# First attention stage: rounded probabilities transposed by TensorE instead of by DMA, and the projections moved to the end of a unit

### Which function is being tuned?

```python
initial = hidden_states[:, :CTX_LEN]          # CTX_LEN = 256
remaining = hidden_states[:, CTX_LEN:]
comp = jax.nn.relu(initial @ W1 + b1) @ W2 + b2
comp = comp.reshape(B, POOL_OUT, CTX_LEN // POOL_OUT, D).mean(axis=2)   # POOL_OUT = 64
remaining_out = _cross_attn(remaining, comp, Wq, Wk, Wv, Wo)   # 16 heads of 16
initial_out = _causal_self_attn(initial, Wq, Wk, Wv, Wo)
return jnp.concatenate([initial_out, remaining_out], axis=1)
# x = layernorm(x + this); the router's logits x @ Wg + bg follow
```

### What was edited?

The rounded probabilities ph are no longer transposed by DMA. TensorE transposes them in eight float16 pieces into the bank ps_t[1], seen as float16, behind the router's products (the gate), and ScalarE copies the result to pth. The remainders pl still go by DMA. The bank is shared with the projections, so a projection now comes last in a unit, behind the values product; its evictions on ScalarE and VectorE move by one iteration or later in it. The transpose of the maxima moves between the two halves of the values product, VectorE's remainder moves ahead of the tile's moments, and ScalarE's exponential for the router moves to the end of its iteration.

```diff
--- before.py
+++ after.py
@@ -257,6 +257,7 @@
         ps_t = [ctx.enter_context(nc.psum_tensor(f"a_ps_t{i}", [P, 512], F32)) for i in range(2)]
         ps_o = ctx.enter_context(nc.psum_tensor("a_ps_o", [P, 512], F32))
         ps_m = ctx.enter_context(nc.psum_tensor("a_ps_m", [P, 512], F32))
+        PT = ps_t[1][:, :].bitcast(F16)
         OUT = ps_o[:, 0:HEADS * VW]
         MT = ps_m[:, 0:128]
         LG = ps_o[:, 272:336].rearrange("p (j a e) -> p j a e", j=4, a=2)
@@ -288,8 +289,8 @@
         q_ready, qh_done, ql_done = sig("q_ready"), sig("qh_done"), sig("ql_done")
         s_ready, max_done, mt_ready, mts_done, sh_ready, exp_done = (
             sig(n) for n in ("s_ready", "max_done", "mt_ready", "mts_done", "sh_ready", "exp_done"))
-        ph_done, pl_done = sig("ph_done"), sig("pl_done")
-        pth_in, ptl_in = ([sig(f"{name}{i}") for i in range(2)] for name in ("pth_in", "ptl_in"))
+        ph_done, pl_done, t_ready, pth_done = (sig(n) for n in ("ph_done", "pl_done", "t_ready", "pth_done"))
+        ptl_in = [sig(f"ptl_in{i}") for i in range(2)]
         pv_ready, rs_done, o_done = sig("pv_ready"), sig("rs_done"), sig("o_done")
         ot_ready = sig("ot_ready")
         wo_ready, r_done, st_done, mv_done = sig("wo_ready"), sig("r_done"), sig("st_done"), sig("mv_done")
@@ -348,8 +349,6 @@
                     loads_till(u - 1)
 
                     need(sp, pv_ready, u - 1)
-                    sp.wait_ge(ph_done, u + 1)
-                    sp.dma_start(pth[u % 2][:, :, :], ph[u % 2][:, :], transpose=True).then_inc(pth_in[u % 2], 16)
                     sp.wait_ge(pl_done, u + 1)
                     sp.dma_start(ptl[u % 2][:, :, :], pl[u % 2][:, :], transpose=True).then_inc(ptl_in[u % 2], 16)
                 loads_till(2 * UNITS)
@@ -490,6 +489,8 @@
                 split_x(1)
 
                 for n in range(-2, UNITS + 7):
+                    if job_at(n - 1):
+                        high_job(*job_at(n - 1))
                     u = n + 1
                     if 0 <= u < UNITS:
 
@@ -497,13 +498,9 @@
                         need(act, pl_done, u - 1)
                         act.activation(prob[u % 2][:, :], ps_s[u % 2][:, :], ACT.Exp, scale=float(HD) ** -0.5).then_inc(exp_done, 1)
 
-                        need(act, pth_in[u % 2], 16 * (u // 2))
+                        need(act, t_ready, u - 1)
                         act.wait_ge(exp_done, u + 1)
                         act.activation(ph[u % 2][:, :], prob[u % 2][:, :], ACT.Copy).then_inc(ph_done, 1)
-                    g = group_done(n, 7)
-                    if g is not None:
-                        act.wait_ge(ld_done, g + 1)
-                        act.activation(lex[:, :, :], ld[:, :, :], ACT.Exp).then_inc(ex_done, 1)
                     pieces = turned_pieces(n)
                     for i, tile in pieces:
                         act.wait_ge((xt_ready, ot_ready)[i], tile + 1)
@@ -511,9 +508,12 @@
                         own = slice(pieces[0][0], pieces[-1][0] + 1)
                         act.activation(xoh[n % 2][:, own, :, :].rearrange("p i c q -> p i (c q)"), TURNED[:, own, :], ACT.Copy
                                        ).then_inc(xoh_done, 1)
-                    job = job_at(n)
-                    if job:
-                        high_job(*job)
+                    u = n + 1
+                    if 0 <= u < UNITS:
+
+                        need(act, pv_ready, u - 1)
+                        act.wait_ge(t_ready, u + 1)
+                        act.activation(pth[u % 2][:, :, :].rearrange("p j q -> p (j q)"), PT, ACT.Copy).then_inc(pth_done, 1)
                     u = n + 2
                     if u < UNITS:
 
@@ -523,6 +523,10 @@
                     if K is not None and K > 1:
                         split_x(K)
                     beside(n)
+                    g = group_done(n, 7)
+                    if g is not None:
+                        act.wait_ge(ld_done, g + 1)
+                        act.activation(lex[:, :, :], ld[:, :, :], ACT.Exp).then_inc(ex_done, 1)
 
             @block.tensor
             def _(pe):
@@ -666,6 +670,18 @@
                     if group_done(n, 7) is not None:
                         pe.wait_ge(base_done, group_done(n, 7) + 1)
 
+                def turn_maxima(u):
+                    t = tile_of(u - 4)
+                    if t is not None:
+
+                        pe.wait_ge(r_done, t + 1)
+                    if u < UNITS:
+
+                        pe.wait_ge(max_done, u + 1)
+                        if u == 0:
+                            projected("values", 0, 0)
+                        pe.transpose(MT, mx[u % 2][:, :], c["ident"][:, :]).then_inc(mt_ready, 1)
+
                 for what in ("keys", "queries", "values", "hidden"):
                     project(what, 0, 0)
 
@@ -695,10 +711,6 @@
                     if n == 0:
                         projected("queries", 0, 0)
                     turn_rows(n)
-                    if job_at(n):
-
-                        projected(*job_ahead(n))
-                        project(*job_at(n))
                     g = group_done(n, 7)
                     t = tile_of(n - 5)
                     if n == 0:
@@ -729,17 +741,14 @@
                         for j in range(4):
                             ins = pe.matmul(TOT, c["all"][:, :], oh[:, j, :], start=j == 0, stop=j == 3)
                         ins.then_inc(pf_ready, 1)
-                    t = tile_of(n - 2)
-                    if t is not None:
-
-                        pe.wait_ge(r_done, t + 1)
-                    u = n + 2
-                    if u < UNITS:
-
-                        pe.wait_ge(max_done, u + 1)
-                        if u == 0:
-                            projected("values", 0, 0)
-                        pe.transpose(MT, mx[u % 2][:, :], c["ident"][:, :]).then_inc(mt_ready, 1)
+                    if 0 <= u < UNITS:
+
+                        projected(*job_ahead(n))
+                        pe.wait_ge(ph_done, u + 1)
+                        need(pe, pth_done, u)
+                        for j in range(8):
+                            ins = pe.transpose(PT[:, P * j:P * j + P], ph[u % 2][:, P * j:P * j + P], c["ident_16"][:, :])
+                        ins.then_inc(t_ready, 1)
                     if 0 <= n < UNITS:
 
                         b, v = divmod(n, BU)
@@ -749,8 +758,11 @@
                             pe.wait_ge(vc_hi, 3 * b + 3)
                         heads, keys = unit_shape(v)
                         order = unit_heads(v)
-                        for got_in, turned, parts_of in ((pth_in, pth, (0, 1, 2)), (ptl_in, ptl, (0, 1))):
-                            pe.wait_ge(got_in[n % 2], 16 * (n // 2 + 1))
+                        pe.wait_ge(pth_done, n + 1)
+                        for turned, parts_of in ((pth, (0, 1, 2)), (ptl, (0, 1))):
+                            if turned is ptl:
+                                turn_maxima(n + 2)
+                                pe.wait_ge(ptl_in[n % 2], 16 * (n // 2 + 1))
                             for j in range(8):
                                 if v < U0:
                                     parts = keys // P
@@ -764,6 +776,12 @@
                                     ins = pe.matmul(out, turned[n % 2][:, j, :], val[i], start=turned is pth and i == j == 0,
                                                     stop=turned is ptl and i == 1, skip_group_check=True)
                         ins.then_inc(pv_ready, 1)
+                    else:
+                        turn_maxima(n + 2)
+                    if job_at(n):
+
+                        pe.wait_ge(pth_done, min(n + 2, UNITS))
+                        project(*job_at(n))
 
             @block.vector
             def _(dve):
@@ -887,10 +905,6 @@
 
                 for n in range(-2, UNITS + 8):
                     low_rows(n - 1)
-                    if job_at(n - 1):
-                        low_job(*job_at(n - 1))
-                        if job_at(n - 1)[0] == "compressed":
-                            masked_keys(job_at(n - 1)[1])
                     if 0 < n <= UNITS:
                         attended_tile(n - 1)
                     g = group_done(n, 6)
@@ -914,6 +928,10 @@
                                           c["base"][:, :].unsqueeze(1).broadcast_to(full), ADD).then_inc(base_read, 1)
                         dve.wait_ge(base_read, g + 1)
                         dve.tensor_tensor(c["base"][:, :], c["base"][:, :], TOT, ADD).then_inc(base_done, 1)
+                    if job_at(n - 1):
+                        low_job(*job_at(n - 1))
+                        if job_at(n - 1)[0] == "compressed":
+                            masked_keys(job_at(n - 1)[1])
                     u = n + 2
                     if u < UNITS:
 
@@ -930,17 +948,20 @@
                             dve.wait_ge(rows_got[t // 4 % 2], 16 * (t // 8 + 1))
                         need(dve, x1_done, t - 1)
```

(17 more changed lines are left out.)

### What does the profiler show before the change?

One profiled execution on the slowest core, in us unless ns is written; L12 is line 12 of the kernel. 1 busy time (PEld: TensorE's weight loads), 2 busy tenths in 40 slices (PEclk: granted clock), 3 DMA queues, 4 the chain that ended last, 5 costly groups with the idle time before them and its releaser, 6 DMA issues. The chain is left out here.

```text
span 1741.4 us, 35810 instructions
## 1 busy us (share of the span) xinstructions
PE 1538.9 (88%) x13586; PEld 1382.0 (79%) x13586; DVE 1218.3 (70%) x2439; ACT 923.2 (53%) x1530; POOL 575.3 (33%) x681
## 2 busy tenths in 40 slices
PE   3899999899881999998599998999989999899995
PEld 2798888887870999998488887888878888788874
DVE  3698797897883888887546657666576665666655
ACT  3565564564642666764355534555345553455533
POOL 0166475564664344444211112111122101211121
PEclk9798796897995899999799999999999999999997
DMA  4687696886963655552222331223412234122340
GB/s 117 120 161 133 142 171 138 144 149 132 168 120 100 217 163 158 169 167 75 64 52 53 61 87 40 64 54 61 87 40 64 54 61 87 40 50 44 61 75 25
DMA packets 376521, 172.79 MB, mean 99 GB/s; under 512 B 321182, under 2 KB 364831, under 8 KB 376224
## 3 DMA queue, kind: packets, MB, share of 16 engines
q1 hardware_dynamic: 366944, 145.24, 40.5%
q0 software_dynamic: 9408, 25.27, 4.5%
HBM read 65.21 MB, written 29.44 MB: 54 GB/s over the span
## 5 line engine op out<-in xcount | busy, mean ns | idle before, releaser
L1742 ACT ACTIVATE c_prob<-c_ps_s,c_nmax 128x128 f32<-128x128 f32 (+7 forms) x64 | 74.5, 1164 | 201.1 <-DVE c_nmax L2011 201.1
L2087 DVE TENSOR_TENSOR c_hl<-c_sq,c_hh 128x512 fp32r<-128x512 f32 x128 | 88.3, 690 | 78.7 <-ACT c_hh L1782 78.7
L1869 PE MATMUL c_ps_o<-c_vh,c_pth 128*128 128x256 f16 x544 | 123.4, 274 | 16.3 <-issue 11.4
L498 ACT ACTIVATE a_prob<-a_ps_s 128x1024 f32<-128x1024 f32 x80 | 82.0, 1025 | 88.5 <-PE a_ps_s L680 88.5
L922 DVE TENSOR_REDUCE a_mx<-a_ps_s 128x16 f32<-128x1024 f32 (+2 forms) x80 | 97.4, 1218 | 41.3 <-PE a_ps_s L622 29.4
L1689 POOL TENSOR_TENSOR c_ve<-c_mv,g_eps 128x1 f32<-128x1 f32 x64 | 27.4, 428 | 296.2 <-DVE c_mv L2081 296.2
L1706 POOL TENSOR_TENSOR c_fve<-c_fmv,g_eps 128x4 f32<-128x4 f32 x16 | 5.1, 317 | 359.7 <-DVE c_fmv L2060 359.7
L1870 PE MATMUL c_ps_o<-c_vl,c_pth 128*128 128x256 f16 x544 | 122.9, 274 | 0.0
L90 PE MATMUL c_ps_s<-c_xh,c_eh 128*128 128x512 f32 (+3 forms) x320 | 120.4, 376 | 2.7 <-DVE c_el L2027 1.5
L2011 DVE TENSOR_REDUCE c_nmax<-c_ps_s 128x1 f32<-128x128 f32 (+7 forms) x64 | 81.8, 1285 | 55.4 <-PE c_ps_s L1859 55.4
L1463 POOL DMA_INDIRECT x<-b_x,b_ids x78 | 78.5, 1006 | 115.4 <-DVE b_x L1426 100.5
(11 more groups left out here) (333 smaller groups left out, 5438.7 us busy)
## 6 DMA issues: line engine op xcount, KB each, us to landing
b_w<-in_mw1b_dram SPq DMA_DIRECT2D x39, 514.0 KB
b_xin<-routed SPq DMA_DIRECT2D x39, 258.0 KB, 3.1
a_raw<-in_xT_dram SPq DMA_DIRECT2D x32, 256.0 KB, 3.4
a_rows<-in_x_dram SPq DMA_DIRECT2D x16, 512.0 KB, 4.5
c_x<-x SPq DMA_DIRECT2D x16, 512.0 KB, 4.2
out_dram<-c_r POOLq DMA_DIRECT2D x16, 512.0 KB, 3.4
raw_w<-in_mw_dram SPq DMA_DIRECT2D x8, 512.0 KB
routed<-t_pad SPq DMA_DIRECT2D x9, 258.0 KB, 2.6
```

The costliest lines, as they stand in the source:

```text
L1869: pe.matmul(out, pth[u % 2][:, at + t, :], vh[:, t, :], start=t == 0, stop=False)
```

### How fast was the old version?

| | |
|---|---|
| time, median of 3 | 1738.58 us (1738.43 to 1741.18) |
| the profiled execution's own time | 1743.39 us |
| its span | 1741.4 us |
| TensorE busy | 1538.9 us (88%) |
| VectorE busy | 1218.3 us (70%) |
| ScalarE busy | 923.2 us (53%) |
| GpSimd busy | 575.3 us (33%) |
| mean granted TensorE clock | 0.932 |
| queue q1 (hardware_dynamic), share of 16 DMA engines | 40.5% |

### What was expected?

TensorE and VectorE together were taken to bound the first stage, TensorE alone at half clock; 50 us of transposes, minus 25 of waits, plus 15 of stalls, minus some 15 of clock gave +25: 1763 us, between 1722 and 1800.

### What happened to the run time?

The kernel now needs 1.1% more time.

| | before | after |
|---|---|---|
| time, median | 1739.88 us (1738.43 to 1741.99, 4 runs) | 1758.76 us (1757.42 to 1761.72, 4 runs) |
| profiled span | 1741.4 us | 1756.5 us |
| ScalarE busy | 923.2 us | 994.3 us |
| TensorE busy | 1538.9 us | 1561.1 us |
| mean granted TensorE clock | 0.932 | 0.950 |

The ratio is 1.0112, with a 95% interval of 1.0095 to 1.0130: the change makes the kernel 19 us slower.

What follows compares the result with a forecast made beforehand.

Steps and rivals of the forecast that it cites:

- the sum: First stage: 50 us of transposes, minus 25 of waits, plus 15 of stalls, minus some 15 of clock: +25 us.
- a serial loop appears: First stage, each unit: shift, exponential, rounding, transposes, copy, scaled maxima, shift; 5.1 us without, 6.5 with a projection.
- The transposes were charged 50 us: TensorE, first stage: eight float16 transposes add 0.5 us a unit, 0.9 in the slower third, about 50 us over 80 units.
- The stalls of the loop were charged 15 us: First stage: the new serial loop adds 15 us of new stalls.
- 2.3 us of TensorE work: Behind the loop, TensorE has only about 2.3 us of other work to put under 2.1 us of ScalarE plus hand-overs.
- The gain by fewer waits for DMA: TensorE, first stage: waits for second parts, with smaller ones for first parts and residual sum; about 25 us to win.
- The clock may have given back more than was forecast: First stage: a steadier TensorE should hold the full clock longer, giving back some 15 us.

### Why the direction and size were right and two terms of the sum wrong

**The main cause.** The change puts ScalarE's copy of the transposed probabilities, 1.02 us, between the rounding and the scaled maxima, and TensorE's wait for the rounding ahead of the transposes. Both lie on a loop that closes once per unit: shift, exponential, rounding, transposes, copy, scaled maxima, next shift. In the changed kernel, shortening the copy to one piece of eight gave back 0.7% (1744.16 us), taking away the wait for the rounding (the transposes read the probabilities of the unit before) 1.0% (1739.39 us), and both together 1.9% (1728.47 us), where the changed kernel took 1758.76 us. So the two links together are more than the whole loss of 1.1%: about 33 us, against a gain of 0.75% or 13 us from the rest of the change, which leaves the loss of about 19. A copy of the same size put into the old kernel right ahead of the scaled maxima, beside transposes and a wait that cost nothing, made that one 2.1% slower (from 0.9970 to 1.0180 of the time before, 1734.78 to 1767.32 us). It started later there than in the change, so this is no price of the change's own copy; that one is the 0.7% above, or 0.85% where the wait is gone already (1.0010 to 0.9925).

**The forecast of 1763 us was slower by 24; measured were 19, inside the range of 1722 to 1800.** It had said that a serial loop appears and that a full-clock unit takes 5.1 us without a projection and 6.5 us with one, 0.6 us more on average than before. The trace has 4.92 and 6.43 us between the starts of the exponentials, and the 40 units in the middle of the batches took 216.1 us before and 237.5 after, nearly all at full clock and 0.53 us more each. This step was right. The sum that was made beside it, though, priced the loop and the transposes wrongly.

**The transposes were charged 50 us; they are no net cost.** The duration was about right (eight in 0.45 us, forecast 0.5), but TensorE's busy time was taken as time that every added instruction lengthens. With eight transposes of a constant per unit, whose result nothing uses, the old kernel took 1735.58 us, within its interval of no change. At full clock the median pair of units grew by 0.34 us, not by 0.9. TensorE was busy for 9.14 of 10 us in such a stretch of the old kernel, so part of the added work could go into gaps; how much no run isolates. Against the rest stood the clock: half-level time in the stage fell from 133.6 to 82.6 us in the profiled executions.

**The stalls of the loop were charged 15 us; they are the largest term.** Loosening both links was worth 1.9% of 1740, about 33 us. The forecast compared the 2.1 us of exponential and rounding with the 2.3 us of TensorE work that stand behind the shift, and so saw only the wait for the rounding. It had the copy in its list of the loop, but gave it no term: ScalarE was 53% busy on the page, which hid that it works in series with TensorE here. In the stretch of 4.92 us ScalarE idles only for 0.47 and 0.59 us.

**The projection's new place is no cause of its own, but it opens the wait.** With the new order alone the kernel took 1732.64 us, 0.25% less than before. Its middle units took 222.4 us in place of 216.1, and the rest of the stage gave that back and more. With the old order the wait for the rounding cost nothing (5.6 us of waits in the stage, all where no projection stood ahead of it), and in the new order it is 21.0 us of waits and 1.0% of the time. In the old order the projection's 1.5 us stand on TensorE between the shift and the transposes and cover ScalarE; in the new one they stand behind the values product and cover nothing of it.

**The gain by fewer waits for DMA came, and was put at 25 us.** Waits of TensorE for the second parts fell from 12.4 us to none in the list, those for the first parts went with their DMA, and those for the residual sum and the maxima too. The kernel before had (total us, times, longest us):

```profile
PE a_ps_m L742 <- DVE a_r L932: 5.4, 10, 0.8
PE a_ps_o L764 <- DMA a_pth<-a_ph: 5.3, 6, 1.5
...
PE a_ps_m L742 <- DVE a_mx L922: 4.0, 5, 2.1
```

That is 27 us of waits taken out; how much of it shortened the stage no run isolates. Few such waits are no sign of a fast kernel here: with both links of the loop loose, those for the second parts were back at 16.4 us, and that kernel was the fastest of all (1728.47 us).

**The clock may have given back more than was forecast.** Lower-level time in the stage fell from 133.6 to 73.0 us. TensorE runs at half speed there, so 61 us less of it is worth up to 30 us, an estimate, where 15 were forecast. It fell in the two runs with one part alone too (to 93.9 us with the order, to 82.6 us with the transposes). The Trainium skill, "TensorE: Matmul & The Clock Gate", section "Part 1: The HAM clock gate (the "warmup" mystery)", says that the throttled state is the default and that activity releases it. The run with the transposes alone agrees: TensorE with more to do in each unit shows the full clock in more of the stage. The order alone gave it no more work and raised the clock nearly as much, so added work is not the whole of it.

The errors cancelled: 50 for transposes was too much, 15 for the loop too little. That the sum came within 6 us of the measured change is luck in good part. In units the account closes: the 40 units in the middle of the batches took 21 us more, and the other 39 intervals of the stage, where the lower clock level mostly lies, 7 us less (255.5 before, 248.6 after, with 122.6 and 73.0 us of it at the lower level). Together these are the 14.5 us by which the stage grew in the profiled executions.

The Trainium skill, "VectorE: DVE Perf Modes", section "Rules for kernel authors", advises TensorE for a 128x128 transpose if a PSUM destination is fine, and the DMA crossbar otherwise. This case is the second sort, since the result has to stand in SBUF as the weights of the values product, and the trace agrees: the DMA's 3.9 us from issue to landing (the median) lay mostly under other work, with 5.3 us of waits for it in the whole stage, while the copy out of PSUM did not.

### What carries over to other kernels?

Before an operation moves from DMA to engines, write down the loop that closes once per iteration, with every engine's program order in it, and ask whether the new pieces stand on it; a latency of 3.9 us outside the loop is cheaper than a copy of 1 us inside. A low share of busy time says nothing about that: ScalarE was 53% busy over the whole program before the change and became a link of the loop that sets the pace of its first stage. And where an order is changed together with an added wait, look for the work that used to cover it, since the same wait can be free in one order and cost 1% in the other.

### What was not expected of the hardware?

Eight added float16 transposes per unit, 640 in all and 0.45 us of TensorE a unit at full clock, left the kernel's time as it was (ratio 0.9989, 0.9965 to 1.0012), and the mean granted clock of the whole program rose from 0.932 to 0.944 in the profiled executions; over all executions it was 0.923 to 0.939 before and 0.938 to 0.945 with the transposes. What exactly raised it is open, as the order alone raised it too, to 0.940 (0.936 to 0.944).
